# Centred identity folded into the experts' products, and a re-ordered opening, in a fused attention and mixture-of-experts kernel

## The edit

POOL builds a 128 x 8 x 8 identity pattern (`eye_hc`), and from it `tg_centre` in the layout of `mix`, 1,024 elements a partition, and adds it to `mix` in two halves; each batch's `wmix` then holds the centred identity as well (a batch's two gates add up to 1). The eight products of `centred_out` go. The fillers ahead of the first transposes are two instead of four, and after them one and a half instead of two; four fillers come into the tail. On DVE the second part's statistics move from ahead of the first part's normalisation to behind its queries, and the mask of experts moves behind the first row maxima.

```diff
@@ POOL
+            def centres():
+
+                pool.wait_ge(masks_ready, 4)
+                pool.tensor_tensor(tg_centre[:].rearrange("p c (k h) -> p c k h", h=16),
+                                   eye_hc[:].rearrange("p c (k o) -> p c k o", o=1).to_broadcast([P, HC, HC, 16]),
+                                   h16_mask[:].rearrange("p (a b h) -> p a b h", a=1, b=1).to_broadcast([P, HC, HC, 16]), ALU.mult).then_inc(tg_centre_ready, 1)
+                pool.wait_ge(tg_centre_ready, 1)
+                pool.wait_ge(tg_ready, 1)
+                pool.tensor_scalar(tg_centre[:], tg_centre[:], -1.0 / D, tg[:, 1:2], ALU.add, ALU.mult).then_inc(tg_centre_ready, 1)
+
+            def add_centres(half):
+                pool.wait_ge(tg_centre_ready, 2)
+                pool.wait_ge(mix_taken, half + 1)
+                part = slice(4 * half, 4 * half + 4)
+                pool.tensor_tensor(mix[:, part, :], mix[:, part, :], tg_centre[:, part, :], ALU.add).then_inc(mix_ready, 1)
...
+            pool.memset(eye_hc[:], 0.0).then_inc(eye_ready, 1)
+            pool.wait_ge(eye_ready, 1)
+            pool.affine_select(out=eye_hc[:], in_=eye_hc[:], compare_op=ALU.not_equal, fill=1.0,
+                               base=0, pattern=[[-1, HC], [1, HC]], channel_multiplier=0).then_inc(eye_ready, 1)
             pool.memset(bw_diag[:], 0.0).then_inc(bw_cleared, 1)
             rstd1_of(0)
             rstd1_of(1)
...
             clear_top(1)
             clear_vb(0)
+            pool.wait_ge(eye_ready, 2)
+            centres()
             rstd1_of(2)
             normalise1(2)
...
             add_bias(1)
-            pool.wait_ge(tg_ready, 1)
-            pool.wait_ge(centre_ready, 1)
-            pool.tensor_scalar(tg_centre[:], centre[:], tg[:, 1:2], ones_col[:, 0:1], ALU.mult, ALU.mult).then_inc(tg_centre_ready, 1)
+            add_centres(0)
...
                 pick_first_tokens(p)
+                if p == LAST - 1:
+                    add_centres(1)
@@ DVE
             take_bias()
-            statistics1(1)
             normalise1(0)
             mask_keys(0)
             take_queries(0)
+            statistics1(1)
+            row_max(0)
             expert_mask()
-            row_max(0)
@@ PE
-            def centred_out(p):
...
             def experts_out(p):
-                for m in ((0, 1) if p < 2 else (p,)):
+                for m in ((0, 1) if p < 2 else (p, 0)):
                     pe.wait_ge(wmix_taken[m], 1)
+                if p >= LAST - 1:
+                    pe.wait_ge(x1_ready, PARTS + 1)
...
-                              start=False, stop=m >= PART_B - 2)
+                              start=True, stop=True)
...
             k_projection(0)
-            keep_warm(4, s_bank(3))
+            keep_warm(2, s_bank(3))
             inputs_T(0)
-            keep_warm(2, s_bank(3))
+            keep_warm(1, s_bank(3))
+            keep_warm(1, s_bank(3), 256)
             q_projection(0)
...
-            centred_out(0)
             x1_T(LAST)
-            centred_out(1)
             logits(1)
             experts_out(0)
             experts_out(1)
+            keep_warm(1, s_bank(2))
             first_deviations(1)
-            centred_out(2)
-            centred_out(3)
+            keep_warm(2, s_bank(2))
             spread_gates(1)
+            keep_warm(1, s_bank(2))
             mix_part(2)
```

More of the change, by code:

```diff
@@ L105, in block_attention_experts @@
         c_all = sb("c_all", [P, D])
-        tg_centre = sb("tg_centre", [P, P])
+        eye_hc = sb("eye_hc", [P, HC, HC])
+        tg_centre = sb("tg_centre", [P, HC, D])
         mix = sb("mix", [P, HC, D])
@@ L188, in block_attention_experts @@
         pair_cleared, pair_ready, top_cleared = sem("pair_cleared"), sem("pair_ready"), sem("top_cleared")
-        vb_cleared, centre_ready = sem("vb_cleared"), sem("centre_ready")
+        vb_cleared, centre_ready, eye_ready = sem("vb_cleared"), sem("centre_ready"), sem("eye_ready")
         bw_cleared, bw_placed = sem("bw_cleared"), sem("bw_placed")
@@ L193, in block_attention_experts @@
         a_steps, a_ready = sem("a_steps"), sem("a_ready")
-        mix_filled, mix_ready = sem("mix_filled"), sem("mix_ready")
+        mix_filled, mix_taken, mix_ready = sem("mix_filled"), sem("mix_taken"), sem("mix_ready")
         ln1_steps, rstd1_ready, xn_ready = sem("ln1_steps"), sem("rstd1_ready"), sem("xn_ready")
@@ L423, in take_expert_products @@
                 act.wait_ge(mix_filled, half + 1)
-                nc.scalar.activation(mix[:, 4 * half:4 * half + 4, :].rearrange("p c d -> p (c d)"), ps_y[:], ACT.Copy, scale=tg[:, 1:2]).then_inc(mix_ready, 1)
+                nc.scalar.activation(mix[:, 4 * half:4 * half + 4, :].rearrange("p c d -> p (c d)"), ps_y[:], ACT.Copy, scale=tg[:, 1:2]).then_inc(mix_taken, 1)
             def tangent(n):
@@ L687, in _, with keep_warm @@
             mm = nc.tensor.matmul
-            def keep_warm(count, bank):
+            def keep_warm(count, bank, cols=512):
                 for n in range(count):
-                    mm(bank, warm[:, 0:P], warm[:], start=True, stop=True)
+                    mm(bank[:, 0:cols], warm[:, 0:P], warm[:, 0:cols], start=True, stop=True)
             def spread_bias():
@@ L721, in k_projection @@
                 if p == 2:
-                    pe.wait_ge(mix_ready, 1)
+                    pe.wait_ge(mix_taken, 1)
                 if p == 3:
@@ L900, in mix_part, with experts_out @@
                 last.then_inc(wmix_filled[p], 1)
-            def centred_out(p):
[L904 to L908, removed]
-                    pe.wait_ge(x1_ready, PARTS + 1)
[L910 to L916, removed]
-                for m in ((0, 1) if p < 2 else (p,)):
-                    pe.wait_ge(wmix_taken[m], 1)
+            def experts_out(p):
+                for m in ((0, 1) if p < 2 else (p, 0)):
+                    pe.wait_ge(wmix_taken[m], 1)
+                if p >= LAST - 1:
+                    pe.wait_ge(x1_ready, PARTS + 1)
                 for m in range(PART_B):
```

## The computation

```python
x = x + tanh(g_xattn) * attention(layernorm(x), ctx, ctx)     # 16 heads of 8, 64 queries and 64 keys a batch, |i-j| <= 64
h = layernorm(x)                                              # (x - mean) / sqrt(var + 1e-5)
gates = softmax over the top 2 of (h[:, 0, :] @ Wr.T)         # one choice per batch, from its first token
mid = einsum('blh,erh->belr', h, A)                           # 8 experts of rank 64
out = einsum('belr,ehr->belh', mid, Bw)
x = x + tanh(g_ffn) * (h + einsum('be,belh->blh', gates, out))
```

## The kernel as it stood

| what | value |
|---|---|
| median of 3 runs | 61.76 us (61.62 to 62.13) |
| profiled execution | 62.65 us, span 60.8 us on core 4, the slowest |
| spans of cores 0 to 7 | 59.8, 58.8, 59.5, 59.3, 60.8, 59.6, 59.4, 60.2 us |
| busy: PE, DVE, ACT, POOL | 54.3, 42.3, 32.5, 21.5 us |
| chain that ended last | PE 57%, DVE 19%, ACT 9%, DMA 6%, issue 4% |
| fillers (L691) | 7 of 630 ns and 8 of 568 ns mean |
| POOL's power for the first layernorm (L276) | 4 of 717 ns |
| centred products in the tail (L914) | on the chain in pieces of 0.45, 0.45, 0.64 and 0.45 us, four matmul records each |
| product of experts, parts 0 and 1 (L922) | 1.02 us on the chain, from 51.35 us |

### One profiled run, no edit

The page is one execution under the profiler, slowest core; times in us unless marked ns, Lnnn a source line. Parts: engine busy times, 40 slices in busy tenths (PEclk is TensorE's granted clock), DMA queues, the critical chain, the costliest instruction groups (busy, mean ns, idle before and its releaser), DMA issues.

```text
span 60.8 us, 2766 instructions; the slowest of 8 cores (58.8 to 60.8 us)
## 1 busy us (share of the span) xinstructions
PE 54.3 (89%) x1183; PEld 38.8 (64%) x1183; DVE 42.3 (70%) x127; ACT 32.5 (53%) x78; POOL 21.5 (35%) x47
## 2 busy tenths in 40 slices
PE   2989999999998999987999999999979999979800
PEld 0317443685777677765678766877848897869500
DVE  1519923398968599996799994999582997634430
ACT  2704321689499966299824499626981153250300
POOL 4884796000004999951930005000005003271000
PEclk9999999999999999999999999999999999999999
DMA  0873896000000000000000000000000000002222
GB/s 0 121 238 98 249 274 218 15 0 0 11 0 0 11 0 11 5 0 0 16 0 11 0 0 11 0 0 11 0 0 11 0 0 0 0 11 84 89 94 79
DMA packets 2317, 2.53 MB, mean 42 GB/s; under 512 B 257, under 2 KB 2050, under 8 KB 2306
## 3 DMA queue, kind: packets, MB, share of 16 engines
q1 hardware_dynamic: 2162, 2.23, 11.7%
q10 hardware_dynamic: 144, 0.13, 1.9%
HBM read 1.84 MB, written 0.52 MB: 39 GB/s over the span
## 4 chain that ended last, share of the span: by engine, by line
PE 57%; DVE 19%; ACT 9%; DMA 6%; issue 4%; DVEq 0%
DVE s_top L550 8%; PE ps_s L762 8%; DMA w_qk<-w_qk_dram 6%; PE ps_s L691 4%; PE ps_s L781 4%; PE ps_y L726 4%; PE ps_s L887 3%; ACT wT L414 3%; PE ps_o L818 3%; PE ps_s L792 3%; PE ps_s L922 3%; DVE rden L567 3%; DVE km L534 3%; PE ps_z L714 2%; ACT qm L389 2%
## 5 line engine op out<-in xcount | busy, mean ns | idle before, releaser
L550 DVE TENSOR_REDUCE s_top<-ps_s 128x8 f32<-128x512 f32 x16 | 9.9, 684 | 3.3 <-PE ps_s L762 3.3
L291 POOL TENSOR_TENSOR rstd<-var_eps,minus_half 128x2 f32<-128x2 f32 x4 | 2.8, 700 | 20.2 <-DVE var_eps L509 20.2
L414 ACT ACTIVATE wT<-ps_s 128x1024 f32<-128x1024 f32 x8 | 7.7, 1016 | 4.0 <-PE ps_s L792 4.0
L389 ACT ACTIVATE qm<-qT,head_mask 128x256 f32<-128x256 f32 x16 | 6.8, 496 | 0.0
L276 POOL TENSOR_TENSOR rstd<-var_eps,minus_half 128x2 f32<-128x2 f32 x4 | 2.9, 717 | 10.1 <-DVE var_eps L509 10.1
L818 PEld LDWEIGHTS ps_o<-wT,vb 128*32 128x32 f32 x256 | 4.8, 110 | 1.4
L567 DVE RECIPROCAL rden<-ps_o 128x256 f32<-128x256 f32 x3 | 5.2, 1744 | 0.0
L534 DVE TENSOR_SCALAR km<-kT,head_mask 128x256 f32<-128x256 f32 x16 | 5.1, 380 | 0.1
L281 POOL TENSOR_SCALAR xn<-xt,mean_var,rstd 128x128 f32<-128x128 f32 x6 | 4.9, 827 | 0.4 <-POOL rstd L276 0.2
L818 PE MATMUL ps_o<-wT,vb 128*32 128x64 f32 x256 | 5.0, 219 | 0.0
L762 PE MATMUL ps_s<-km,qT 32*64 32x256 f32 x128 | 4.5, 386 | 0.4 <-ACT wT L414 0.2
(11 more groups left out here) (141 smaller groups left out, 109.2 us busy)
## 6 DMA issues: line engine op xcount, KB each, us to landing
xt<-x_dram SPq DMA_DIRECT2D x4, 128.0 KB, 4.8
cT<-ctxT_dram SPq DMA_DIRECT2D x4, 128.0 KB, 5.5
out_dram<-res SPq DMA_DIRECT2D x4, 128.0 KB, 2.1
a_in<-a_dram SPq DMA_DIRECT2D x1, 256.0 KB, 4.7
bwT<-bwT_dram SPq DMA_DIRECT2D x1, 256.0 KB, 6.5
w_rest<-w_rest_dram SPq DMA_DIRECT2D x1, 132.5 KB, 5.7
w_qk<-w_qk_dram ACTq DMA_DIRECT2D x1, 129.0 KB, 3.7
rows<-rows_dram SPq DMA_DIRECT2D x1, 0.5 KB
```

The lines of the kernel that those rows point to most:

```text
L389: nc.scalar.activation(qm[:, :, j2, a, :], qT[p % 2][:].rearrange("p (b q) -> p b q", b=PART_B), ACT.Copy, scale=head_mask[:, j:j + 1]).th ...
L414: nc.scalar.activation(wT[p % 2][:, :, a, :], ps_s[:].rearrange("p (g a q) -> p g a q", a=GROUP_PAIRS, q=PART_TOK)[:, :, a, :], ACT.Exp, s ...
L550: nc.vector.tensor_reduce(s_top[p % 2][:, :, g, 0:GROUP_HEADS], s_bank(g).rearrange("p (t j k) -> p t j k", t=PART_TILES, k=SEQ), AX_X, AL ...
```

## Forecast, written ahead of the run

The prediction took the path to the first query scores to bound the opening, then mostly second-part work and slack. It summed -0.4 at exp(0), +0.1 in the middle and -0.1 in the tail to 61.4 us, range 60.7 to 62.4.

## On the chip

New time over old: 1.0251, so slower.

The changed kernel takes 63.67 us in the median of four runs (63.23 to 63.81), the kernel before 61.95 us in its four (61.62 to 62.13). The ratio is 1.0251, 95% interval 1.0193 to 1.0309. The likeliest case on record was 61.4 us, with a range up to 62.4 us.

The account below looks back on a forecast made before the run.

Parts of the forecast that it names:

- Scores 0.5 to 1.0 us earlier: Opening: moving the statistics ends DVE's wait, two fewer fillers shorten TensorE's; scores start 0.5 to 1.0 us earlier.
- Most of that given back by the second part, which is now late: Opening: second part's chain now starts after qT; transpose of maxima on core 4 about 14.3 us against 14.40.
- The first exp 0.4 us earlier: End of opening: exp(0), which waited 0.4 us on the centred experts, gains about 0.4 us.
- The build as 5.5 us (3.0 + 2.5): After the opening: POOL builds the centred identity over 1,024 elements, estimated 3.0 + 2.5 us, beginning near 15 us.
- the third part's xn 1.3 us late: Middle: xn near 22.7 us instead of 21.35, about 0.5 us late for TensorE, mostly inside slack.
- The strongest way to slower that was named: POOL's build takes 2 us more than estimated; third part's transposes, maxima, key scores slip past the slack, about 62.6 us.
- the other way that was named: Fewer fillers could let the clock rise later on some core; no size given.
- +0.1 us in the middle: Middle: the sum's term of +0.1 us, with the third part's late xn mostly inside slack from DVE's longer chain.
- -0.1 us in the tail: Tail: the sum's term of -0.1 us; eight products leave, but most filled waits for DVE, ACT and POOL.
- fillers only filling gaps: Tail: the four fillers put in fill gaps again after the eight products leave; no separate size given.
- The 0.15 us at the last x1 transposes: Tail: the last x1 transposes gain 0.15 us as eight products leave.

Follow-up runs that it names:

- The new opening alone: Kernel before with only second part's statistics behind first queries, experts' mask behind first row maxima, two and one and a half fillers: 61.88 us, ratio 0.9977.

## Review

### Why the prediction was wrong

The forecast was a small gain, 61.4 us; the kernel took 63.67 us, against 61.95 for the one before.

**The main cause.** The new POOL operations are long, and while one runs, a DVE operation that scales or masks from SBUF to SBUF waits for its end. The first operation of the build of the centred identity (1.93 us) caught, on six of the eight cores, the mean of the experts, four numbers a partition. It went from 0.17 to as much as 1.24 us, and the first exp came 1.06 us later after the first row maxima. On the other two cores, where a load landed late, it caught the scaling of the output weights instead (0.29 to 1.08 and 1.87 us); with 1.08 us the first exp was 0.79 us later than on a core with as late a load and no build. The first addition to the experts' products (1.32 us) caught one key mask of the third part (0.35 to 1.36 us), and the third exp came another 1.00 us later. With the build and the additions taken out and all else of the change kept, so that the kernel leaves out the centred term, it took 61.56 us, ratio 0.9937 to the kernel before; the mean was 0.17 us again. With the first addition only moved about 3 us later, under reductions that read PSUM, the key masks fell from 2.65 to 1.64 us and exp 1 to exp 2 from 9.82 to 8.80. With the same work cut into pieces of 128 elements, the mean took 0.42 us and ordinary cores had spans of 59.3 us instead of 60.7. For the last two kernels the times are those of one run each (62.51 and 61.19 us); the stage times carry the argument.

The Trainium skill, page "SBUF — State Buffer", sections "SBUF: two separate sides" and "Who interferes with whom", states the rule: DVE in a mode that uses two ports and GpSimd (POOL) take a shared port pair by an exclusive lock, whoever starts first holds it for the whole instruction, and the other fully blocks; tensor_scalar can enter such a mode, tensor_reduce on trn2 can't. The runs agree where they can show it: the mean ended 0.03 us and the key mask 0.15 us after POOL's operation, the pieces cut it to about one piece, and the reduction `a_sum` kept its 0.68 us inside the build. The other direction is seen too: in the kernel before, on core 1, a normalisation that POOL started at 6.91 us, while DVE masked keys (6.35 to 7.48), took 1.16 us where about 0.8 is usual. In which mode DVE ran its operations no run shows.

**Scores 0.5 to 1.0 us earlier: right.** The forecast was that the first row maxima start earlier, once the second part's statistics stand later and two fillers are gone. They start at 9.7 us in the median of the cores instead of 10.2, and the latest core at 11.1 instead of 11.9. The two edits were not tried apart.

**Most of that given back by the second part, which is now late: right only in part.** On core 3, whose scores are early, statistics, power, two normalisations and a transpose brought the transposes of the maxima to 12.45 us, 4.1 us after the queries (4.4 forecast). With POOL's build taken out, this is the chain that ends last on such a core (core 1 of that run). On the cores where the first exp was late it was another limit, which the forecast missed: ACT places the experts' weights ahead of the second keys and waits for their load until 8.6 to 10.4 us. The new opening alone took 61.88 us, ratio 0.9977 (0.9937 to 1.0017). With the placing moved as well, exp 0 was at most at 15.75 us instead of 16.49, and two runs took 61.02 and 61.03 us.

**The first exp 0.4 us earlier: this step failed.** The first exp had waited for the centred experts, and the forecast took the mean of the experts, which the centring needs, as fixed DVE work. Held up by POOL's build, the exp started 1.06 us later after the first row maxima; in the median of the cores it started at 16.2 us instead of 15.85. Without POOL's build the new opening gave 0.2 us at this point in one kernel and nothing in another, and not 0.4.

**The build as 5.5 us (3.0 + 2.5), and the third part's xn 1.3 us late: wrong twice.** The second term was below its own basis, as eight times 0.37 us is 3.0. The build took 3.1 us (1.93 + 1.16), started at 12.9 us and not near 15, and xn of the third part was ready at 20.52 us on an ordinary core, ahead of TensorE at 21.09. The strongest way to slower that was named, a longer build delaying POOL's queue, did not happen either; the kernel was slower by another road. Nor did the other way that was named, a clock that rises later with fewer fillers: the first filler that takes 0.38 us and not 0.6 starts at 4.9 to 9.5 us on the eight cores, against 5.0 to 9.9 before. Only with the work in pieces, at 5.9 us of build, did the queue delay show: 0.85 us from exp 0 to exp 1, on five of the eight cores.

**+0.1 us in the middle: this step failed most.** For the stretch between the first exp and the last the sum had +0.1 us; it was 1.00 us. The sum counted what POOL's queue delays, and gave no term to what POOL does to DVE. The trace of before already had the warning, unread: on core 4 the third part's four key masks took 1.66 us where the second part's took 1.14, beside POOL's small operations.

```profile
15.89 1.14 DVE L534 TENSOR_SCALAR km<-kT,head_mask 128x256 f32<-128x256 f32 x4
...
25.15 1.66 DVE L534 TENSOR_SCALAR km<-kT,head_mask 128x256 f32<-128x256 f32 x4
25.27 0.82 POOL L287 TENSOR_TENSOR xc<-xt,c_all 128x256 f32<-128x256 f32 x1
```

**-0.1 us in the tail, fillers only filling gaps: wrong in sign.** The forecast was that the products taken out had mostly filled waits and that the fillers put in their place fill them again. From exp 3 to the last result it was 0.27 us more. The first of the fillers stood ahead of the product for the deviations, whose input was ready at 52.0 us. Without that filler the last gates came 0.31 us earlier and the kernel took 63.41 us. The 0.15 us at the last x1 transposes did not come: the second tile's transpose waited for DVE's x1 with and without the centred products.

The sum by what was measured, on cores with equally early scores: 1.06 + 1.00 + 0.27 = 2.33 us lost between the first row maxima and the end, less about 0.5 us won ahead of them in the median core, leaves 1.8 us; the kernel lost 1.7.

### What to carry to other kernels

Before work is put on an idle POOL, lay its instructions over DVE's timeline: what counts is not how long POOL's queue gets, but which DVE operations from SBUF to SBUF start while a long one is running, and whether one of them is on the path. Do it for more than one core: a load that lands 1 to 2 us later puts another DVE operation under the same POOL work. Put long POOL operations under DVE's reductions or cut them up, and look for a DVE operation that takes longer in one part than in its twins: it is the cheapest warning of this kind. A wait removed in an opening is worth only as much as the next load that stands in another engine's queue allows, so follow each engine's queue to its next DMA.

### What the runs showed that had not been expected

A DVE operation on four elements a partition can cost 1.23 us, for what counts is the rest of the other engine's instruction and not its own size.

POOL's writes alone are enough: the scaling of the output weights on DVE, issued while POOL cleared a buffer of values (11.99 to 12.94 us), took 0.64 us and ended at 13.03; it took 0.29 us where the clearing was over. In a kernel with the new opening alone and ACT's placing of the experts' weights moved it is the same on all eight cores: 0.62 to 0.64 us, ending 0.08 us after the clearing. No run was made for this alone.

POOL's cost is not proportional to its elements: 0.39 us for 128 in a piece of the build (some of it beside DVE), 0.74 for an addition of 256, 1.29 for 512, and 1.93 for the build of 1,024, where one operand was a mask repeated. The scaling of 1,024 took 1.16 us, while 128 took 0.37 before.
